# Layer 0 of a two-layer graph attention kernel: row chunks in pairs, smaller load buffers, another initial order

### What does this kernel compute?

```python
h = relu(layernorm(x))                        # x: 4096 x 64
Wh = h @ W;  e = leaky((Wh @ a_src)[:, None] + (Wh @ a_dst)[None, :], 0.2)
att = softmax(where(adj > 0, e, -9e15), axis=1)          # 4096 x 4096, adj int32
x = x + elu(att @ Wh)                                    # layer 0, all 4096 rows
h = relu(layernorm(x))
Q, K, V = h @ Qw + Qb, h @ Kw + Kb, h @ Vw + Vb          # layer 1: 8 heads of 64
e = leaky(S1[i, class(adj[i, j])] + S2[j, class(adj[i, j])], 0.2)
out = softmax(e, axis=1) @ V per head
return x + out @ Pw + Pb
```

### What does the change do?

- Layer 0 goes through 4 passes, each over a pair of row chunks: VectorE makes 1024 columns of a tile in one operation, TensorE still uses 512 columns per matmul, for the two halves in turn.
- `raw` is loaded in pieces of 4 tiles of one chunk (1 MB) into 8 buffers, `pos` has 3 buffers of 4 tiles of a pair.
- The sums of a pair use banks 0 to 2 and are copied out before the next pair begins; they are transposed, scaled and normalised for 8 blocks (of 128 rows) at a time, in VectorE operations where ScalarE had single-block ones.
- GpSimd makes three of the eight pieces of codes (after the first layer norm), VectorE five.
- ScalarE starts the weight loads after `x` has landed; TensorE does the products of the weights before it transposes `h`; ScalarE casts the first two pieces between the copies of `h` transposed.

```diff
-    RS, PN, TS = 3, 4, 16
+    RS, PN, TS = 8, 3, 6
-    TG = 4
+    TG = 2
...
-    PARTS = [(0, 2), (2, 4), (4, 6), (6, 7), (7, 8)]
...
             for u in range(NU1):
...
                 if u >= RS:
                     sp.wait_ge(cast_done, u - RS + 1)
+                    if u - RS < 2 * NG1 and u % 2 == 0:
+                        coded, count = CODED[(u - RS) // 2]
+                        sp.wait_ge(coded, count)
+                c, g, _ = unit(u)
+                sp.dma_start(raw[:, u % RS, :, :], adj[c, g * UJ // G8][:, g * UJ % G8:g * UJ % G8 + UJ, :])\
+                    .then_inc(raw_ld[u % RS], 16)
...
         def _(act):
+            act.wait_ge(ld_x, 16)
             act.dma_start(qkv[:, :, :], QKV).then_inc(ld_w1, 16)
...
+            def cast(u):
+
+                act.wait_ge(raw_ld[u % RS], 16 * (u // RS + 1))
+                if u // 2 >= PN:
+                    act.wait_ge(t0_made, (u // 2 - PN + 1) * UJ)
+                nc.scalar.activation(pos[:, u // 2 % PN, :, u % 2 * CH:(u % 2 + 1) * CH], raw[:, u % RS, :, :], ACT.Relu)\
+                    .then_inc(cast_done, 1)
...
+            for g in range(LN0):
+                act.wait_ge(hT_ps, g + 1)
...
+                if g in (1, 3):
+                    cast(g // 2)
...
+            def sums_out(q):
+
+                act.wait_ge(t0_used, (q + 1) * NJ)
+                if q > 0:
+                    act.wait_ge(a0_tr, q)
+                for m in range(3):
+                    nc.scalar.activation(A0s[:, m, :], ps[:, m, :], ACT.Copy).then_inc(a0_sb, 1)
...
+            def products0(p, jq):
+
+                t1 = (jq + 1) * TG
+                pe.wait_ge(t0_made, p * NT + t1)
...
+                elif jq == 0:
+                    pe.wait_ge(a0_sb, 3 * p)
...
                 def values():
+                    for half in range(2):
+                        for e in range(TG):
+                            last = nc.tensor.matmul(ps[F * e:F * e + F, half, :], W0e[:, jq * TG + e, :], moving(e, half),
+                                                    start=first, stop=last_jq)
...
                 def weights():
+                    for half in range(2):
+                        for e in range(TG):
+                            r, jt = 32 * (2 * half + e), jq * TG + e
+                            last = nc.tensor.matmul(ps[r:r + 32, 2, :], d0e[:, jt:jt + 1].to_broadcast([P, 32]),
+                                                    moving(e, half), start=first, stop=last_jq, tile_position=(0, r))
```

More of the change, by code:

```diff
@@ L41, in graph_attention_share @@
     NQ = H // 4
-    NU = NI * NG
-    RS, PN, TS = 3, 4, 16
+    NP = NI // 2
+    UJ = 4
+    NG1 = NT // UJ
+    NU1 = NI * NG1
+    RS, PN, TS = 8, 3, 6
+    CH2 = 2 * CH
+    IB2 = 2 * IB
     US = 3
-    R1S = 3
-    TG = 4
+    TG = 2
     NJ = NT // TG
@@ L53, in graph_attention_share @@
     ABSENT = 1e30
-    PARTS = [(0, 2), (2, 4), (4, 6), (6, 7), (7, 8)]
[L56 to L60, removed]
+    EARLY = 4
     JE = EARLY * IB
@@ L205, in graph_attention_share @@
         srow_ps, srow_sb, srow_st = sem("srow_ps"), sem("srow_sb"), sem("srow_st")
-        rrow_ld = [sem(f"rrow_ld{s}") for s in range(R1S)]
+        rrow_ld = [sem(f"rrow_ld{s}") for s in range(2)]
         raw_ld = [sem(f"raw_ld{s}") for s in range(RS)]
@@ L259, in segments, with unit, classes @@
             return [(0, 0, JE), (0, JE, NT)] + [(S, 0, NT) for S in range(1, len(kvals))]
-        CODED = [[(code_p, 1)], [(code_v, 1)], [(code_v, 2)], [(code_p, 2)]]
-        def classes(eng, g, e0, e1):
-            return eng.tensor_scalar(code[:, g * G8 + e0:g * G8 + e1, :], raw[:, g % RS, e0:e1, :], float(KC - 1), -1.0,
+        CODED = [(code_p, g + 1) if g < POOL_CODES else (code_v, g + 1 - POOL_CODES) for g in range(NG1)]
+        def unit(u):
+            p, g, half = u // (2 * NG1), u // 2 % NG1, u % 2
+            return 2 * p + half, g, half
+        def classes(eng, g):
+            return eng.tensor_scalar(code[:, g * UJ:(g + 1) * UJ, :], raw[:, 2 * g % RS, :, :], float(KC - 1), -1.0,
                                      ALU.min, ALU.max)
@@ L278, in _, with load_rows1 @@
             sp.dma_start(a0s[:, :], a0).then_inc(ld_w0, 16)
[L280 to L288, removed]
+            def load_rows1(p):
+                if p >= 2:
+                    sp.wait_ge(t0_made, (p - 1) * NT)
+                src = s1_dram[p * IB2:(p + 1) * IB2, :].rearrange("t i -> (t i)")
+                sp.dma_start(r0[:, p % 2, :], src.partition_broadcast(P)).then_inc(rrow_ld[p % 2], 16)
+            for u in range(NU1):
+                if u == RS + 4:
                     sp.wait_ge(srow_sb, 1)
                     sp.dma_start(s1_dram, srow[:, :]).then_inc(srow_st, 16)
-                if u == RS + 3:
+                if u == RS + 6:
                     sp.wait_ge(srow_st, 16)
                     load_rows1(1)
-                    load_rows1(2)
-                if u >= 3 * NG and u % NG == 0:
-                    load_rows1(u // NG)
+                if u >= 4 * NG1 and u % (2 * NG1) == 0:
+                    load_rows1(u // (2 * NG1))
                 if u >= RS:
                     sp.wait_ge(cast_done, u - RS + 1)
[L299 to L302, removed]
+                    if u - RS < 2 * NG1 and u % 2 == 0:
[4 more added lines that the diff above has]
+                    .then_inc(raw_ld[u % RS], 16)
             sp.wait_ge(own_sb, 1)
@@ L335, in _ @@
                                     pattern=[[-1, P]], channel_multiplier=1).then_inc(ident, 1)
-            for g in (0, 3):
-                pool.wait_ge(raw_ld[g % RS], 16 * (g // RS + 1))
-                classes(nc.gpsimd, g, 0, G8).then_inc(code_p, 1)
+            pool.wait_ge(ln_done, LN0)
+            for g in range(POOL_CODES):
+                pool.wait_ge(raw_ld[2 * g % RS], 16 * (2 * g // RS + 1))
+                classes(nc.gpsimd, g).then_inc(code_p, 1)
             link = Chain(pool, gstep)
@@ L380, in ln_square, with rows_r, values0 @@
                     .then_inc(ln_sq, 1)
+            def cast(u):
[4 more added lines that the diff above has]
+                    .then_inc(cast_done, 1)
+            def rows_r(p):
+                r = r0[:, p % 2, :]
+                if p == 0:
+                    act.wait_ge(rrow_ps, 1)
+                    for t in range(2):
+                        nc.scalar.activation(r.rearrange("p (q t i) -> p q t i", t=2, i=P)[:, :, t, :],
+                                             ps[:, 2 + t, :].rearrange("p (q i) -> p q i", i=P), ACT.Relu, bias=dm[:, 1:2])\
+                            .then_inc(rrow_z, 1)
+                else:
+                    act.wait_ge(rrow_ld[p % 2], 16 * ((p + 1) // 2))
+                    nc.scalar.activation(r, r, ACT.Relu, bias=dm[:, 1:2]).then_inc(rrow_z, 1)
+                act.wait_ge(rrow_z, p + 2)
+                nc.scalar.activation(r, r, ACT.Exp, scale=-(1.0 - SLOPE)).then_inc(rrow_done, 1)
+            def values0(t0, t1):
+                for t in range(t0, t1):
+                    nc.scalar.activation(W0e[:, t, :], W0e[:, t, :], ACT.Copy, scale=d0e[:, t:t + 1]).then_inc(w0e_s, 1)
+            ln_square(0, 0, NT // 2)
             act.wait_ge(w0T_ps, 1)
             nc.scalar.activation(w0T[:, :], ps[0:F, 4, 0:F], ACT.Copy).then_inc(w0T_sb, 1)
+            ln_square(1, NT // 2, NT)
             act.wait_ge(wa_ps, 1)
@@ L403, in _ @@
                 .then_inc(s_sb, 1)
[L405 to L444, removed]
             act.wait_ge(s_ps, 2)
@@ L451, in _ @@
                     .then_inc(s_sb, 1)
+            for g in range(LN0):
+                act.wait_ge(hT_ps, g + 1)
+                nc.scalar.activation(h0T[:, g * 4:(g + 1) * 4, :], ps[:, g, :].rearrange("p (q i) -> p q i", i=P), ACT.Copy)\
+                    .then_inc(hT_sb, 1)
+                if g in (1, 3):
+                    cast(g // 2)
+            act.wait_ge(dshift, 1)
+            nc.scalar.activation(th0[:, :], d0[:, :], ACT.Exp, scale=1.0 - SLOPE).then_inc(dexp, 1)
+            nc.scalar.activation(d0e[:, :], d0[:, :], ACT.Exp, scale=SLOPE).then_inc(dexp, 1)
+            rows_r(0)
+            act.wait_ge(dexp, 2)
+            cast(2)
+            act.wait_ge(srow_ps, 1)
+            nc.scalar.activation(srow[:, :], ps[0:NT, 4, 0:P], ACT.Copy).then_inc(srow_sb, 1)
+            cast(3)
             values0(2 * G8, NT)
-            cast(2)
-            cast(3)
+            cast(4)
+            cast(5)
             junk = bt[:, :, :].rearrange("p t c -> p (t c)")
             def squares(g):
-                for s, count in CODED[g]:
-                    act.wait_ge(s, count)
+                for k in range(2 * g, 2 * g + 2):
+                    act.wait_ge(*CODED[k])
                 if g >= 1:
@@ new lines, in pair_elu, with pair_square @@
+            def pair_elu(q):
+                t0, t1 = q * IB2, (q + 1) * IB2
+                act.wait_ge(h_ready, q + 1)
```

(188 more changed lines are left out.)

313 lines of the change are left out of this document (132 added, 181 removed).

### Where does the old version spend its time?

How to read it: one execution, slowest core, us unless ns; L and a number is a source line. 1 busy time by engine, 2 the same in 40 slices (tenths; PEclk the granted TensorE clock), 3 DMA queues, 4 the chain that set the end, 5 groups by cost and what they waited for, 6 DMA issues and landing times.

```text
span 655.4 us, 9651 instructions; the slowest of 8 cores (647.8 to 655.4 us)
## 1 busy us (share of the span) xinstructions
PE 593.4 (91%) x3530; PEld 198.3 (30%) x3530; DVE 595.8 (91%) x1020; ACT 438.5 (67%) x968; POOL 31.0 (5%) x21
## 2 busy tenths in 40 slices
PE   1559989788999999998998999999999999899993
PEld 1522233232333323332322233322333232232222
DVE  4789969599779999999979999999988899999987
ACT  2398479788978784865567865874865664466613
POOL 0220000000000000000000000000000008300001
PEclk9998979989999999999999999999999999899997
DMA  8758999999999941300000300000000000000000
GB/s 223 278 188 241 328 345 306 323 337 322 341 321 313 360 200 50 129 1 0 1 1 0 129 1 1 1 2 0 1 1 1 1 0 1 1 0 1 1 1 13
DMA packets 7590, 78.11 MB, mean 119 GB/s; under 512 B 1673, under 2 KB 1705, under 8 KB 2930
## 3 DMA queue, kind: packets, MB, share of 16 engines
q1 hardware_dynamic: 7092, 76.62, 35.0%
q10 hardware_dynamic: 446, 0.83, 0.4%
HBM read 77.14 MB, written 0.29 MB: 118 GB/s over the span
## 4 chain that ended last, share of the span: by engine, by line
PE 58%; DVE 19%; DMA 16%; ACT 4%; issue 3%; SPq 1%; DVEq 0%
PE ps L1427 26%; DMA raw<-in_adj 13%; PE ps L1434 13%; DVE T L980 9%; PE ps L1269 9%; PE ps L1276 4%; DVE T0s L980 4%; ACT pos L410 3%; PE ps L1466 2%; DMA a0s<-in_a 2%; DMA layer_row_scores<-srow 1%; DVE T L836 1%; PE ps L1305 1%; PE ps L1327 1%; DVE stat L767 1%
## 5 line engine op out<-in xcount | busy, mean ns | idle before, releaser
L980 DVE SCALAR_TENSOR_TENSOR T<-R,th,M 128x512 f32<-128x512 f32 x336 | 234.9, 762 | 3.8 <-PE ps L1434 3.7
L836 DVE SCALAR_TENSOR_TENSOR T<-r,th,pos 128x512 f32<-128x512 f32 x256 | 180.3, 756 | 8.5 <-issue 4.3
L1427 PE MATMUL ps<-T,Ws 128*64 128x512 f32 x672 | 153.5, 602 | 0.5 <-DVE T L980 0.4
L617 ACT ACTIVATE Ws<-h,bt 128x64 f32<-128x64 f32 x512 | 129.3, 335 | 20.7 <-PE ps L1434 10.6
L1269 PE MATMUL ps<-T,wh 128*64 128x512 f32 x512 | 126.8, 625 | 5.9 <-DVE T L836 5.9
L410 ACT ACTIVATE pos<-raw 128x4096 bf16<-128x4096 int32 x32 | 115.1, 3612 | 24.3 <-DMA raw<-in_adj 24.1
L980 DVE SCALAR_TENSOR_TENSOR T0s<-R,th,M 128x512 f32<-128x512 f32 x176 | 119.6, 742 | 2.4 <-PE ps L1434 2.0
L1434 PE MATMUL ps<-T,bt 128*32 128x512 f32 x672 | 80.1, 597 | 6.6 <-DVE T L980 6.6
L1427 PE MATMUL ps<-T0s,Ws 128*64 128x512 f32 x352 | 80.7, 597 | 2.6 <-ACT A0s L490 1.3
L607 ACT ACTIVATE M<-Mt,onesF 128x512 bf16<-128x512 bf16 x64 | 46.2, 722 | 50.0 <-DVE T L980 34.9
L1427 PEld LDWEIGHTS ps<-T,Ws 128*64 128x64 f32 x672 | 46.2, 138 | 101.6 <-issue 96.9
(11 more groups left out here) (224 smaller groups left out, 346.1 us busy)
## 6 DMA issues: line engine op xcount, KB each, us to landing
raw<-in_adj SPq DMA_DIRECT2D x32, 2048.0 KB, 15.6
R<-row_scores SPq DMA_DIRECT2D x3, 2048.0 KB, 6.9
r<-layer_row_scores SPq DMA_DIRECT2D x7, 256.0 KB, 14.5
xs<-in_x SPq DMA_DIRECT2D x1, 1024.0 KB, 8.1
qkv<-in_qkv ACTq DMA_DIRECT2D x1, 390.0 KB
av<-in_a ACTq DMA_DIRECT2D x1, 256.0 KB
row_scores<-sT SPq DMA_DIRECT2D x1, 144.0 KB
pw<-in_Pw ACTq DMA_DIRECT2D x1, 128.0 KB
```

The source lines that it names most:

```text
L617: w = nc.scalar.activation(Ws[:, u, h, :], h0[:, jt, :], ACT.Copy, scale=dd[:, jt, S * H + h:S * H + h + 1])
L836: nc.vector.scalar_tensor_tensor(out=T0[:, num % TS, :], in0=r0[:, ic % R1S, :], scalar=th0[:, jt:jt + 1], in1=pos[:, (ic * NG + jt // G8) ...
L980: p = nc.vector.scalar_tensor_tensor(out=T[u][:, h, :], in0=R[g % 2][:, h, :], scalar=th[:, jt, S * H + h:S * H + h + 1], in1=M[:, u, :], ...
L1427: last = nc.tensor.matmul(ps[p0:p0 + F, 3 * Q + hh // 2, :], Ws[:, u, h, :], T[u][:, h, :], start=(jt == j0), stop=(jt == j1 - 1))
```

### What were the times without the change?

| what | value |
|---|---|
| time, median of 3 runs | 656.78 us (655.55 to 657.13) |
| the profiled execution's own time | 657.22 us |
| span of the profiled core | 655.4 us (cores 647.8 to 655.4) |
| PE busy | 593.4 us (91%) |
| DVE busy | 595.8 us (91%) |
| ACT busy | 438.5 us (67%) |
| chain that ended last | PE 58%, DVE 19%, DMA 16%, ACT 4% |

### What did the forecast say?

The prediction took layer 0 to be bound by each core's 64 MB adjacency loads, with layer 1 unchanged. It summed 656.8 - 8 (start) - 6 (VectorE tail) + 3 (boundary waits) = about 646 us, range 634 to 660.

### Did it help?

New time over old: 1.0202, so slower.

The changed kernel takes 669.51 us (667.12 to 672.02), the kernel before 656.19 us: ratio 1.0202, 95% interval 1.0159 to 1.0245. It is 13 us slower. Executions in which one die of the chip ran at a lower granted clock, 683 us once for the kernel before, 682.5 and 686.9 us for the run with the old start, are left out of every time and ratio here.

The account below looks back on a forecast made before the run.

Parts of the forecast that it names:

- 8 us at the start: Start of layer 0: eight 1 MB buffers, freed in smaller pieces, and earlier casts regain 8 of 11.6 us lost loading.
- 6 us in the tail: Layer 0 after the last load: the part of the VectorE savings that lies on the path, about 6 us.
- the new waits: Layer 0 pass boundaries: TensorE waits for sum copies and handing over, 2 to 3 us three times; 3 us charged.
- The loads bind, and the gap at the start is filled: Layer 0: 64 MB of adjacency per core binds; filling the slow loading between 32 and 64 us gains 8 us.
- VectorE is cheaper, of which 6 us lie in the tail: Layer 0: 1024-column operations save 5 to 15 us, normalising is batched; about 6 us after the last load counts.
- Three boundaries of 2 to 3 us, of which the supply leaves 3 us: Layer 0 pass boundaries: without a second bank set TensorE waits three times; supply hides part, 3 us charged.
- the discount: Layer 0 pass boundaries: supply hides part of three waits of 2 to 3 us, so only 3 us is charged.
- The other side: Layer 0: first products 5 us later and unhidden boundaries costing 9 us against 8 gained, about 663 us; slower 0.20.
- 663 us: Whole kernel: forecast end if later first products and three unhidden boundaries outweigh the start's gain; slower 0.20.

### Why was the prediction wrong?

The prediction said 646 us: the loads of the adjacency bind layer 0, bigger and more buffers give 8 us at the start and cheaper VectorE work 6 us in the tail, and the new waits cost 3 us. Measured were 669.5 us against 656.2.

**Main cause.** The change made TensorE the limit of layer 0 from the first pass on (VectorE waited 25.3 us for TensorE before making probabilities, 1.5 us in the kernel before), and at the same time put three costs into TensorE's way, of about equal size. Taken out one at a time, each brings the time down by about 10 us (known to some 3 us): sum banks of its own for the second pass 9.4 us, pieces of work moved in the queues of the last two passes 9.4 us, the weights loaded and multiplied in the old order 10.0 us. With all three out the kernel took 644.5 us, 26 us less and 13 us faster than before (ratio 0.9805, 0.9773 to 0.9836). The step that failed is the price of what stops TensorE: the sum charged 3 us for the boundaries between passes and nothing for the later start and the order of the queues, where the runs showed some 26 us, twice the slowdown.

That the kernel without the three costs comes near the 646 us forecast is in part luck. The 6 us in the tail are not in it: from the last copies of layer 0 on it takes 391.0 us, the kernel before 388.0.

**"The loads bind, and the gap at the start is filled": undone by the later start.** Loads did bind the first half: the casts of the kernel before waited 20.9 us for them between 48 and 170 us, and none of the changed kernel's did up to 155 us. The gap between 32 and 64 us was hardly filled: 193 and 249 GB/s against 168 and 243. With what came in ahead of 32 us (347 against 292 GB/s from 16 us on) the changed kernel had moved 1.6 MB more by 64 us, an estimated 5 us of loading at 323 GB/s. The prediction had the first casts come earlier; the first one came later (35.5 us against 31.5), since it now stood behind the weights' products, and until it no buffer was given back. With the old order put back alone it came at 22.3 us, and the DMA moved 341 and 295 GB/s in the same two stretches: the gain at the start was there to be had, and the same change took it away. Half way through the layer the changed kernel was 9.9 us ahead all the same; what made up the rest of that lead no run shows.

**"VectorE is cheaper, of which 6 us lie in the tail": more than forecast in size, without effect.** A 1024-column operation takes 1279 ns (median) against 2 x 744 ns, and the 128 of them are busy 159.1 us where the 256 were 180.3 us, 21 us less (forecast: 5 to 15). But in the last 100 us of layer 0 before, TensorE was busy 102.63 of 102.68 us at full clock. What VectorE saves there cannot move the end. The prediction had itself noted that TensorE was busy throughout towards the end, and still credited the 6 us.

**"Three boundaries of 2 to 3 us, of which the supply leaves 3 us": the discount failed.** The copies take 1.54 us, as forecast (1.6), but they stand in ScalarE's queue behind work already begun: TensorE stood 4.57, 2.42 and 2.42 us. After the first stop the clock granted to TensorE was 0.50, so that a group of 1.94 us took 3.68 us, and the like followed the others. With separate banks for one pass of the four, which frees the first two boundaries in part, 9.4 us came back, three times what was charged for all three. The supply did not hide them, since TensorE was the limit.

**Not seen at all: the order of work in the queues.** The diff also moves where, within a pass, ScalarE does the ELU and copies the scores. In the third pass ScalarE came to the ELU at 192.48 us, behind copies that wait for TensorE's sixth to eighth group of the pass; VectorE waited 7.7 us for it, and in the last pass 5.0 us for the scores, and TensorE 3.1 and 2.1 us for VectorE. With the ELU put ahead of the copies and VectorE's first maximum of the scores put later, the last two passes took 56.6 and 57.5 us instead of 62.4 and 61.6, and the kernel 661.4 us.

**The other side was named, but priced too low.** The prediction gave a later start of 5 us and three open boundaries as the way to 663 us. The first probabilities came 8.8 us later (46.8 against 38.1 us), and since TensorE was the limit from then on, the delay went to the end: with the old order alone the probabilities came 14.3 us earlier, the last copies of layer 0 12.6 us earlier, and the kernel took 660.9 us. Its 663 us had no term for the order of the queues.

A remaining 3.2 us lie behind the start of the last copies of layer 0: TensorE waited 3.2 us for them (1.3 before), and the granted clock was 0.84 for 21 us instead of 1.00. All five traces of changed kernels show the stretch from there to the end within 0.3 us of each other (390.9 to 391.2 us, before 388.0), so no edit touched it.

### What carries over to other kernels?

When a change lifts the limit that a profile shows, the next engine's stops begin to count: list its waits in the new order of the queues, and price each by the work already begun on the engine that must end it, not by the length of the copy itself. A double buffer given up (here a second set of sum banks) costs the wait, the queue ahead of it and the slower clock behind it. In a large rewrite, test its parts alone: here three small edits turned 2.0% slower into 2.0% faster.

### What did the runs show of the hardware?

**The clock after a stop.** These windows of the changed kernel are stretches at the lower level (granted clock 0.50, 1.2 of 2.4 GHz):

```profile
157.90:161.30 3.40, 3.40 (x16) 0.60 (x16) 1.48 (x2) 2.51 (x2) 0.00 (x0) 0.50 0.99 349
168.10:171.50 3.40, 3.40 (x14) 0.45 (x10) 0.00 (x0) 0.00 (x0) 0.00 (x0) 0.50 1.02 349
```

Ahead of the first one TensorE had been idle for 2.42 us, until 156.56 us. Ahead of the second it shows no idle time, only 32 small products of the sums (64 columns and 1 column) between 163.8 and 167.5 us. With separate banks the same small products followed 512-column work without a stop at the first boundary, and the clock stayed at 1.00 (99.19 to 105.00 us). Two stretches of 3.4 us at half clock cost an estimated 3.4 us of work; if both come of the stop, which is not shown by itself, the 2.42 us cost TensorE at least as much again afterwards. The Trainium skill, "TensorE: Matmul & The Clock Gate", section "HAM oscillation — how this bites in real kernels", says the like of waits for DMA: the next stretch of work starts at the low clock, which costs time on top of the wait; this trace agrees, with waits for ScalarE in place of DMA (4.57 us, then a group at 0.50). The same section reports a kernel in which PSUM double-buffering gave no further gain; here a second set of banks for one pass of four gave 9.4 us.

**VectorE beside GpSimd.** In the kernel before, GpSimd's conversion of codes (POOL) ran while VectorE made probabilities:

```profile
44.19 4.53 POOL L266 TENSOR_SCALAR code<-raw 128x4096 int8<-128x4096 int32 x1 [19.69 <-DMA raw<-in_adj]
...
45.18 4.74 DVE L836 SCALAR_TENSOR_TENSOR T<-r,th,pos 128x512 f32<-128x512 f32 x2
```

One of the two VectorE operations took 4081 ns, against a median of 744 ns; these 3.3 us are part of the 7.1 us that TensorE waited for probabilities. In the changed kernel GpSimd makes its codes between 19.7 and 29.2 us, while VectorE waits for TensorE, and the longest of its 128 operations takes 1286 ns at a median of 1279. The Trainium skill, "SBUF — State Buffer", section "SBUF: two separate sides", says that the two engines share a pair of ports which one of them holds for a whole instruction, for a VectorE operation with two inputs in SBUF against a GpSimd operation that reads SBUF; both operations here are of that kind, and the 4.1 us agree with it: begun at 45.18 us, the VectorE operation ended 0.5 us after GpSimd's, at 48.72. Against it stands VectorE's operation just ahead, also with two inputs in SBUF, which took only 0.68 us (from 44.58 us) beside the same GpSimd one. No run here isolates it.
